# A GNN kernel's attention pass: bf16 in three parts for the look-up tables, and a new order of VectorE's work in a step

## What was changed

The two-column table `tbl` is kept as three bf16 parts for each value (value, rest, rest of the rest), 6 columns, and the transposed one-hot as bf16 instead of fp32. `look_up` is then a bf16 matmul with 6 columns for each tile, and VectorE adds the three parts with a reduction into SBUF (`logit_parts`) before the logits. VectorE makes the three parts: those of a1 once ahead of the pass, those of the maximum in each `running_max`, where the work of `rescale` goes too. The order within a step changes: `flush_A` 4 to 7 come ahead of both `maxima`, flushes 0 and 1 stand together behind the longer `running_max`, and the late pieces of the sort come before the logits instead of after them. All functions called are in the diff or in the kernel above.

```diff
@@ -200,10 +200,11 @@
 
         recI = xn_mem[:, 0:TA].bitcast(INT32)
         recS = xn_mem[:, TA:TA + TA // 2].bitcast(BF16)
+        lm = xn_mem[:, TA + TA // 2:2 * TA + TA // 2 + 1]
         padv = xn_mem[:, 2 * TA + TA // 2 + 4:3 * TA + TA // 2 + 4]
         tone = xn_mem[:EP, 0:8 * TA // 2].bitcast(FP16).rearrange("p (h k t) -> p h k t", h=2, k=4)
         o = 4 * TA
-        o += TA
+        ta1 = xn_mem[:, o:o + TA]; o += TA
         tx = xn_mem[:, o:o + TA]; o += TA
         winA = xn_mem[0:1, o:o + TA].bitcast(INT32); o += TA
         assert o <= NT * D
@@ -213,13 +214,13 @@
         wl = z(32, 2 * D).rearrange("p (k d) -> p k d", k=2)
         xtr = z(544, 2 * D).rearrange("p (h c) -> p h c", h=2)
         dots = z(1056, 5 * D).rearrange("p (t d) -> p t d", d=D)
-        tbl = z(32, 2 * TA).rearrange("p (t c) -> p t c", c=2)
+        tbl = z(32, 3 * TA, BF16).rearrange("p (t c s) -> p t c s", c=2, s=3)
         fm = z(4060, 160).rearrange("p (h n) -> p h n", h=2)
         o = 0
         seg1 = xt_mem[:, o:o + 3 * 512].bitcast(BF16).rearrange("p (h k s) -> p h k s", h=3, k=8); o += 3 * 512
         vsel = xt_mem[:, o:o + 1024].rearrange("p (k s) -> p k s", k=8); o += 1024
         segw = xt_mem[:, o:o + 1024].rearrange("p (k s) -> p k s", k=8); o += 1024
-        onet = xt_mem[:, o:o + 2 * 1024].rearrange("p (h k s) -> p h k s", h=2, k=8); o += 2 * 1024
+        onet = xt_mem[:, o:o + 2 * 512].bitcast(BF16).rearrange("p (h k s) -> p h k s", h=2, k=8); o += 2 * 512
         assert o <= NT * HC
         winhot = z(4240, TA)
         a1t = z(5050, P)
@@ -932,9 +933,10 @@
                 pe.wait_ge(S("onet_ready"), o + 1)
                 pe.wait_ge(S("tbl_ready"), o + 1)
                 if o:
-                    pe.wait_ge(S("logit_ready"), o)
+                    pe.wait_ge(S("am_read"), o)
                 for k in range(8):
-                    last = m.matmul(bank[3][:, 2 * k:2 * k + 2], onet[:, o % 2, k, :], tbl[:, 8 * o + k, :], start=True, stop=True)
+                    last = m.matmul(bank[3][:, k * 6:k * 6 + 6], onet[:, o % 2, k, :],
+                                    tbl[:, 8 * o + k, :, :].rearrange("p c s -> p (c s)"), start=True, stop=True)
                 last.then_inc(S("am_ready"), 1)
 
             def sum_rows(o, k):
@@ -1414,9 +1416,15 @@
                                        ALU.add, ALU.add).then_inc(S("recI_ready"), 1)
 
             for b, (lo_, n) in enumerate(halves):
-                st.did(v.tensor_copy(tbl[:, lo_:lo_ + n, 0], bank[6 + b][:, :n]))
+                st.did(v.tensor_copy(ta1[:, lo_:lo_ + n], bank[6 + b][:, :n]))
+            st.did(v.memset(lm[:, 0:1], 0.0))
             st.did(v.memset(acc_mem[:, :(BKT_A + 1) * AC], 0.0))
             st.settle()
+            st.run(v.tensor_copy(tbl[:, :, 0, 0], ta1))
+            st.run(v.tensor_tensor(padv, ta1, tbl[:, :, 0, 0], ALU.subtract))
+            st.run(v.tensor_copy(tbl[:, :, 0, 1], padv))
+            st.run(v.tensor_tensor(tbl[:, :, 0, 2], padv, tbl[:, :, 0, 1], ALU.subtract))
+
             def one_hots(o):
 
                 if o >= 3:
@@ -1434,30 +1442,29 @@
             def running_max(o):
 
                 h, t8 = o % 2, slice(8 * o, 8 * o + 8)
-                run_at = fm[:, h, 16:24]
-                vm, run = (fm[:, h, c:c + 8] for c in (0, 8))
-                new = tbl[:, t8, 1]
+                new, old = lm[:, 8 * o + 1:8 * o + 9], lm[:, t8]
+                vm, run, res, gap = (fm[:, h, c:c + 8] for c in (0, 8, 16, 56))
                 dve.wait_ge(S("v_maxed"), 2 * o + 2)
                 st.run(v.tensor_tensor_scan(run, tx[:, t8], vm, 0.0 if o == 0 else fm[:, 1 - h, 15:16], ALU.mult, ALU.max))
-                st.run(v.tensor_tensor(run_at, run, tbl[:, t8, 0], ALU.add))
-                v.scalar_tensor_tensor(new, run_at, 0.01, run_at, ALU.mult, ALU.max).then_inc(S("tbl_ready"), 1)
-
-            def rescale(o):
-
-                h = o % 2
-                gap = fm[:, h, 56:64]
-                dve.wait_ge(S("tbl_ready"), o + 1)
-                if o:
-                    st.run(v.tensor_tensor(gap, tbl[:, 8 * o - 1:8 * o + 7, 1], tbl[:, 8 * o:8 * o + 8, 1], ALU.subtract))
-                else:
-                    st.did(v.memset(gap[:, 0:1], 0.0))
-                    st.run(v.tensor_tensor(gap[:, 1:], tbl[:, 0:7, 1], tbl[:, 1:8, 1], ALU.subtract))
-                st.did(v.tensor_tensor(gap, gap, tx[:, 8 * o:8 * o + 8], ALU.mult))
+                st.run(v.tensor_tensor(res, run, ta1[:, t8], ALU.add))
+                st.run(v.scalar_tensor_tensor(new, res, 0.01, res, ALU.mult, ALU.max))
+                st.did(v.tensor_copy(tbl[:, t8, 1, 0], new))
+                st.run(v.tensor_tensor(gap, old, new, ALU.subtract))
+                st.did(v.tensor_tensor(res, new, tbl[:, t8, 1, 0], ALU.subtract))
+                st.run(v.tensor_tensor(gap, gap, tx[:, t8], ALU.mult))
+                st.run(v.tensor_copy(tbl[:, t8, 1, 1], res))
+                v.tensor_tensor(tbl[:, t8, 1, 2], res, tbl[:, t8, 1, 1], ALU.subtract).then_inc(S("tbl_ready"), 1)
+
+            def logit_parts(o):
+
+                dve.wait_ge(S("am_ready"), o + 1)
+                v.tensor_reduce(fm[:, o % 2, 24:40], bank[3][:, :48].rearrange("p (n s) -> p n s", s=3), X_AXIS, ALU.add)\
+                    .then_inc(S("am_read"), 1)
 
             def logit_sum(o):
 
-                am = bank[3][:, 0:16].rearrange("p (k c) -> p k c", c=2)
-                dve.wait_ge(S("am_ready"), o + 1)
+                am = fm[:, o % 2, 24:40].rearrange("p (k c) -> p k c", c=2)
+                dve.wait_ge(S("am_read"), o + 1)
                 st.did(v.tensor_tensor(fm[:, o % 2, 40:48], am[:, :, 0], pay[:, o % 4, :, HC - 1], ALU.add))
 
             def logit_leak(o):
@@ -1489,44 +1496,36 @@
 
             for s_ in range(OCTS + 3):
                 turns_, sums_ = 0 <= s_ - 1 < OCTS, 0 <= s_ - 2 < OCTS
-                late = [g for g in range(4 * SCATTERED_FIRST, 4 * BODIES) if s_ in (late_step(g), late_step(g) + 1)]
                 if s_ >= 3:
                     wins = offsets_A(2 * (s_ - 3) + 1)
-                    flush_A(s_ - 3, 4, wins)
-                    flush_A(s_ - 3, 5, wins)
+                    for k in range(4, 8):
+                        flush_A(s_ - 3, k, wins)
                 if turns_:
                     maxima(s_ - 1, 0)
-                if s_ >= 3:
-                    flush_A(s_ - 3, 6, wins)
-                if turns_:
                     maxima(s_ - 1, 1)
-                if s_ >= 3:
-                    flush_A(s_ - 3, 7, wins)
-                if turns_:
                     running_max(s_ - 1)
                 if sums_:
                     wins = offsets_A(2 * (s_ - 2))
                     flush_A(s_ - 2, 0, wins)
-                if turns_:
-                    rescale(s_ - 1)
-                if sums_:
                     flush_A(s_ - 2, 1, wins)
                 if s_ < OCTS:
                     one_hots(s_)
+                for g in range(4 * SCATTERED_FIRST, 4 * BODIES):
+                    if s_ == late_step(g):
+                        late_onehot(g)
+                    if s_ == late_step(g) + 1:
+                        late_group(g)
+                if turns_:
+                    logit_parts(s_ - 1)
+                if sums_:
+                    flush_A(s_ - 2, 2, wins)
                 if turns_:
                     logit_sum(s_ - 1)
                 if sums_:
-                    flush_A(s_ - 2, 2, wins)
+                    flush_A(s_ - 2, 3, wins)
                 if turns_:
                     logit_leak(s_ - 1)
                     logit_less(s_ - 1)
-                for g in late:
-                    if s_ == late_step(g):
-                        late_onehot(g)
-                    else:
-                        late_group(g)
-                if sums_:
-                    flush_A(s_ - 2, 3, wins)
 
             def offsets(Q):
```

## What the kernel has to compute

```python
def _L0_gnn_ref(features, indices, W_layer, b_layer, w_a1, b_a1, w_a2, b_a2):
    h = features @ W_layer.T + b_layer
    a1 = (h @ w_a1.T + b_a1)[:, 0]
    a2 = (h @ w_a2.T + b_a2)[:, 0]
    row, col = indices[0], indices[1]
    v = jax.nn.leaky_relu(a1[row] + a2[col], negative_slope=LEAKY_SLOPE)
    m = jax.ops.segment_max(v, row, num_segments=n)
    ev = jnp.exp(v - m[row])
    s = jax.ops.segment_sum(ev, row, num_segments=n)
    att = ev / s[row]
    return jax.ops.segment_sum(att[:, None] * h[col], row, num_segments=n)
...
x = x + _L0_gnn_ref(_layernorm(x), edge_index, ...)   # the block of this change
x = x + _L0_ffn_ref(_layernorm(x)[None], ...)[0]
x = x + _L1_gnn_ref(_layernorm(x), edge_index, edge_type_3, edge_attr_32, ...)
x = x + _L1_ffn_ref(_layernorm(x)[None], ...)[0]
```

## The kernel as it stood

| | |
|---|---|
| median of three | 6470.03 us (6456.65 to 6472.99) |
| the profiled execution | 6456.65 us, span 6454.8 us |
| VectorE busy | 4417.6 us, 68% |
| TensorE busy (matmul) | 4699.0 us, 73% |
| GpSimd busy | 4372.9 us, 68% |
| ScalarE busy | 2187.1 us, 34% |
| gathers of the attention pass (L516) | start from 1207.0 to 2247.3 us |

### One profiled run, no edit

How to read it: one execution, slowest core, us unless ns; L and a number is a source line. 1 busy time by engine, 2 the same in 40 slices (tenths; PEclk the granted TensorE clock), 3 DMA queues, 4 the chain that set the end, 5 groups by cost and what they waited for, 6 DMA issues and landing times.

```text
span 6454.8 us, 90577 instructions
## 1 busy us (share of the span) xinstructions
PE 4699.0 (73%) x24953; PEld 2958.1 (46%) x24953; DVE 4417.6 (68%) x9840; ACT 2187.1 (34%) x5729; POOL 4372.9 (68%) x4197
## 2 busy tenths in 40 slices
PE   6379876388988875666666777777778766766777
PEld 2145443266666643343444554444446433443555
DVE  8889876277777678666666556666665666666653
ACT  0048665255555521323332322222222222222221
POOL 2778888777777786777777457777772777777400
PEclk9989988688888887999989888888889888788889
DMA  4121111234333313444444234444441444444300
GB/s 137 20 40 27 23 23 22 62 106 108 107 103 102 97 37 93 130 131 131 131 130 131 80 98 131 131 132 132 132 128 50 131 130 131 130 131 130 98 17 20
DMA packets 433251, 616.87 MB, mean 96 GB/s; under 512 B 103631, under 2 KB 314418, under 8 KB 432721
## 3 DMA queue, kind: packets, MB, share of 16 engines
q0 software_dynamic: 187648, 458.07, 27.1%
q1 hardware_dynamic: 238276, 149.30, 8.0%
q10 hardware_dynamic: 6928, 4.62, 0.3%
HBM read 548.13 MB, written 62.63 MB: 95 GB/s over the span
## 4 chain that ended last, share of the span: by engine, by line
POOL 28%; issue 17%; PE 12%; DMA 4%; DVE 4%; POOLq 0%; ACT 0%; DVEq 0%; SPq 0%; ACTq 0%
POOL sort_mem L551 28%; PE banks L1093 4%; DMA sort_mem<-x_d,x_mem 4%; PE banks L989 3%; PE banks L999 2%; PE banks L1083 1%; DVE z_mem L1652 1%; PE banks L1061 1%; DVE xnt_mem L1316 0%; DVE z_mem L1587 0%; POOLq L548 0%; DVE z_mem L1605 0%; PE banks L946 0%; PE banks L979 0%; DMA x_mem<-recB_d 0%
## 5 line engine op out<-in xcount | busy, mean ns | idle before, releaser
L551 POOL DMA_INDIRECT sort_mem<-x_d,x_mem x2568 | 2483.2, 967 | 824.6 <-issue 770.2
L1061 PE MATMUL banks<-z_mem 128*128 128x257 f32 x5136 | 1771.6, 477 | 995.7 <-DVE acc_mem L1544 890.5
L1061 PEld LDWEIGHTS banks<-z_mem 128*128 128x128 f32 x5136 | 1048.7, 228 | 1705.8 <-DVE acc_mem L1544 1187.8
L1652 DVE TENSOR_TENSOR z_mem<-banks,sort_mem 128x512 f32<-128x512 f32 x1284 | 826.8, 686 | 860.2 <-DMA sort_mem<-x_d,x_mem 832.4
L727 ACT ACTIVATE z_mem<-z_mem 128x512 f32<-128x512 f32 x1284 | 768.4, 627 | 1709.1 <-DVE z_mem L1652 1708.3
L1544 DVE TENSOR_TENSOR acc_mem<-acc_mem,banks 128x257 f32 x2568 | 1073.8, 418 | 224.6 <-PE banks L1061 47.9
L507 POOL DMA_INDIRECT recB_d<-acc_mem,sort_mem x740 | 961.5, 1299 | 384.5 <-issue 345.9
L516 POOL DMA_INDIRECT acc_mem<-h_d,xnt_mem x808 | 795.5, 984 | 246.2 <-issue 232.4
L904 PE MATMUL banks<-xnt_mem,acc_mem 125*128 125x512 f16 (+1 forms) x3200 | 604.3, 346 | 96.8 <-ACT acc_mem L610 95.7
L946 PE MATMUL banks<-acc_mem,xnt_mem 128*128 128x257 f32 x1616 | 583.7, 485 | 47.6 <-DVE acc_mem L1487 44.5
L904 PEld LDWEIGHTS banks<-xnt_mem,acc_mem 125*128 125x128 f16 x3200 | 317.3, 101 | 359.1 <-issue 116.8
(11 more groups left out here) (275 smaller groups left out, 5085.5 us busy)
## 6 DMA issues: line engine op xcount, KB each, us to landing
x_mem<-recB_d SPq DMA_DIRECT2D x642, 68.0 KB
sort_mem<-x_d,x_mem POOLq DMA_INDIRECT x2568
x_mem<-at_d SPq DMA_DIRECT2D x428, 64.0 KB
at_d<-x_mem SPq DMA_DIRECT2D x214, 64.0 KB
acc_mem<-h_d,xnt_mem POOLq DMA_INDIRECT x808
acc_mem<-in_edge_attr SPq DMA_DIRECT2D x40, 312.5 KB
recB_d<-acc_mem,sort_mem POOLq DMA_INDIRECT x740, 2.8
recB_d<-acc_mem SPq DMA_DIRECT2D x3, 3672.0 KB, 25.9
```

Source lines behind the costliest of these rows:

```text
L551: pool.indirect_dma_start(out=xg[h % XG][:, k, :], out_offset=None, in_=x_d, in_offset=bass.IndirectOffsetOnAxis(ap=reci[h][:, k, W_SRC:W_ ...
L1061: m.matmul(bank[5 + tile % 3][:, :AC], oneh[:, Q % 2, k, :], msg[:, Q % 2, k, :], start=True, stop=True)\
L1652: v.tensor_tensor(msg[:, Q % 2, 2 * j:2 * j + 2, :D], proj[:, 2 * j:2 * j + 2, :D], xg[h][:, 2 * j:2 * j + 2, :], ALU.mult).then_inc(S("mu ...
```

## Forecast, written ahead of the run

GpSimd's gathers were taken to bound the pass at 10.3 us an oct. 0 to -10 us from GpSimd's waits, 0 to +15 us from full steps and about 0 in the drain made +3 us: 6473 us, range 6452 to 6503.

## Measured

The edit cost 0.83% of the run time.

The changed kernel takes 6520.65 us (median of four, 6514.01 to 6531.18) against 6471.51 us: ratio 1.0083, 95% interval 1.0069 to 1.0095. It is slower by 0.8%, some 50 us.

What follows compares the result with a forecast made beforehand.

Steps and rivals of the forecast that it cites:

- GpSimd sets the pace before: Attention pass: 808 gathers with their issue give 10.3 us an oct; only about 14 us waits for another engine.
- the look-up: TensorE, each oct: 16 matmul passes of 1.92 us become 8 with six columns, perhaps 0.6 us, saving 1.3 us.
- The step that failed: VectorE, each step: 1.45 us of additions nearly cancel against 1.5 us of slack, so GpSimd keeps the pace mostly.
- the new order: VectorE, each step: flushes back to back pay 0.20 us for the one before, three more times, 0.6 us.
- The new operations themselves: VectorE, each step: four small operations at 0.16 us and a reduction of 48 columns, about 0.85 us.
- The wait as slack: VectorE's wait for transposed values, without the first of 106.1 us, counted as 1.5 us of slack a step.
- The order as a cost: VectorE's steps: back-to-back flushes add 0.6 us; late sort pieces (0.55 + 0.54 us) ahead of the logits may overrun by tenths.
- the ring of four octs: Between GpSimd's gathers and TensorE's sums: mostly absorbs steps with late sort pieces that overrun by some tenths of a microsecond.
- Work ahead of the pass: Before the attention pass: four operations over 808 columns cost some 3 us, hidden behind the first gathers.
- The way to slower: VectorE-TensorE loop exceeds 10.3 us; 0.5 us over 101 steps gives +50 us, 6520 us; chance of slower 0.28.
- no change: Whole kernel: +3 us, no change that can be told; chance of the same 0.60.

## Review

### Why the prediction was wrong: VectorE was given more than its wait had to give

**The main cause.** The changed kernel lost 0.83% (medians 6520.65 against 6471.51 us) because VectorE got more to do in each step of the attention pass, and VectorE and TensorE together set a loop that now takes 10.8 us for eight tiles, longer than the 10.3 us that GpSimd needs to gather them. The number that shows it: with three of the new small operations on VectorE taken out, those that make the second and third bf16 part of the maximum, the kernel was back at the time of before (ratio 0.9996, 0.9987 to 1.0006), and GpSimd's wait for TensorE's sums fell from 79.2 to 4.6 us. With the same three operations put back behind the signal that the table is ready, into columns that nothing reads, the loss was whole again (1.0083, 1.0064 to 1.0102). So it is their time on VectorE, not a late table.

**GpSimd sets the pace before: right.** 808 gathers with their issue took 1041.7 us. The prediction left 14 us of that as a wait for another engine, from which up to 10 us could be gained. There was nothing to gain: the 13.7 us are 45 gaps of 0.3 us, as long as those ahead of every other gather. What TensorE saved brought no gain in sight: the look-up fell from 1.92 to 0.34 us a step, further than the 0.6 us predicted, and TensorE then stood still for 1.3 us a step ahead of it and 1.1 us ahead of the one-hots. No run changed the look-up alone.

**The step that failed: what was added, set against VectorE's wait.** The prediction let 1.45 us of additions a step (0.85 us of operations, 0.6 us for flushes back to back) cancel against 1.5 us in which VectorE waited for transposed values. The additions were 1.8 us: 0.9 us of busy time, 0.37 us of flushes that wait for the flush before them, and 0.47 us of issue ahead of flushes, where before there was almost none. The wait gave 1.3 to 1.4 us of its 1.5 and was then down to 0.2 us. What was left over, 0.4 to 0.5 us, is the growth of the step from 10.3 to 10.8 us. This is only an account of VectorE's time in a step; that the overrun is the cause rests on the two kernels above.

**Which term was too small: the new order.** With only the order changed and the fp32 tables kept, VectorE was busy 0.35 us a step more with the same operations, and the two gaps ahead of flushes were there, 0.40 and 0.49 us: 1.2 us, where the prediction had 0.6 us. The new operations themselves made 0.6 us on top of that (8.5 against 7.9 us busy), under the 0.85 us predicted. The kernel without the three operations confirms the balance: it has 1.4 us of additions, about what the prediction had for the whole change, and its step is 10.4 us with the loss gone. The Trainium skill, page "VectorE: DVE Perf Modes", section "The TRN2 errata", puts a fixed extra cost on each VectorE operation with its source in SBUF and confirms (N + 151) / 0.96 ns for an fp32 tensor_tensor of 512 and 2048 columns; for 8 columns that would be an estimate of 166 ns. This case's trace agrees: most of them take 160 to 190 ns, so three operations on eight columns cost as much as one flush of 257 columns, 0.48 us.

**The wait as slack: right for the new order only.** With the new arithmetic in the old order, the additions were 1.4 us a step and hardly any of them came out of that wait: VectorE still waited 1.37 us for the transposes, 79 times in 81 steps (108.0 us between 1300 and 2200 us), and the pass was 86 us longer than before, the slowest of all (1.0124, 1.0107 to 1.0141). There VectorE waited for TensorE, whose transposes stood behind sums that waited for VectorE's flushes, so adding to VectorE pushed the wait along with it. The part of the wait that lay behind ScalarE and the gathered rows could be spent; it fell from 0.6 to 0.1 us a step.

**The order as a cost: half wrong.** Alone, the order cost 0.19% (1.0009 to 1.0028), in spite of its 1.2 us on VectorE, because VectorE's wait for the transposes fell with it to about 0.4 us a step (30.1 us between 1300 and 2200 us) and GpSimd's gaps for TensorE stayed at 0.3 us, like any other. With the bf16 parts it was a gain: 1.0083 with it, 1.0124 without it. Not all of the order helps, it seems: with the late pieces of the sort and the fourth flush (flush 3) put back behind the logits, 1.0083 became 1.0055 (1.0038 to 1.0072). The prediction had the ring of four octs absorb the steps with late pieces; a ring evens out single long steps but not a mean above GpSimd's own, and GpSimd's waits of up to 2.6 us show that it ran full.

**Work ahead of the pass: right in effect.** The four operations over 808 columns cost 7 us and not 3, and were hidden: VectorE then waited 101.4 us for the first transposed values.

**The way to slower was seen, with its price.** The prediction named this loop as the strongest way to slower, 0.5 us over GpSimd's 10.3 us, 6520 us, and the kernel took 6520.65 us. That the figure fits so closely is luck, as the 0.5 us was assumed and not worked out. The way was given too small a chance, since the sum rested on a wait and additions that cancelled to a twentieth of a microsecond, with neither known that well.

**A part that nobody counted: TensorE's clock.** TensorE stands still twice a step after the change, and then sums four tiles at 1.2 GHz in 3.48 us, in the middle of the loop; the granted clock of 1300 to 2200 us is 0.84 against 0.86, and 0.81 where the parts stood in the old order. With sixteen matmuls a step that nothing reads, placed into those two waits, the clock rose to 0.94 and the ratio fell to 1.0051 (1.0032 to 1.0070). So the faster clock gave this loop some 20 us; the intervals are wide enough for a few to 40 us. The Trainium skill, page "TensorE: Matmul & The Clock Gate", section "What's actually happening", says that the throttled clock is the default and that activity releases it; the run with filler agrees, 0.84 to 0.94. It does not follow that the change lost 20 us by its clock, which fell by 0.02 only while the filler raised it by 0.10. And the loss went without any filler: with the three operations gone, the clock was 0.86 as before. What filler would do to the kernel before was not tried.

### What to carry to other kernels

An engine's wait is slack only as far as what it waits for does not in turn wait for that engine; where two engines hand work back and forth within a step, trace the loop once around, sum it, and compare it with the pace of whoever sets the time. A new order of the same operations has a price of its own: here it was the larger part of what was added to VectorE, in gaps that had lain under other waits. When added work and slack come out within some tenths of a microsecond a step, a hundred steps make that tens of microseconds, and "no change" isn't the likeliest case by much.

### What the runs showed of the hardware that was not expected

TensorE made faster by more work: 16 unused bf16 matmuls of 128x128 in each step, about 1.2 us of its time, raised the granted clock of the stretch from 0.84 to 0.94 and took 0.3% off the kernel. The step's cost of a trivial operation: three operations on 8 columns each, 0.16 to 0.19 us busy apiece, made 0.4 us of a step of 10.8 us: (1092.9 - 1048.1) / 101, GpSimd's pass with and without them. And a gather held up by VectorE: in the kernel before, every gather that began 0.05 to 0.95 us into VectorE's bf16 one-hots of 128x1024 (71 of 71) ended 0.80 to 0.83 us after that operation's end and took up to 1.99 us instead of 0.95 us. With the order alone it was 90 of 90, and those 18 us are the whole growth of GpSimd's pass there.
